# A Mamba-2 mixer with a ternary FFN: FFN weights read once and quantised by a rounding and a Sign, and the second tile's mixer moved into the first FFN

## The chip, the core and the metric

The kernel runs on one core of a Trainium2 chip. TensorE does the matmuls (with weight loads beside them), VectorE and ScalarE the elementwise work, GpSimd a part of it, and SyncE issues the DMAs. The metric is device time in microseconds; lower is better.

## What is computed

Two layers over u of shape 4 x 1024 x 512, each a residual and a layer norm. The first is a Mamba-2 mixer (16 heads of 64, state 128, a convolution of 4 taps, chunks of the sequence linked by a state), the second a FFN whose three weight matrices are made ternary.

```python
def ternary_quant(w):
    scale = jnp.mean(jnp.abs(w)) + EPS
    q = jnp.clip(jnp.round(w / scale), -1.0, 1.0) * scale
    return w + jax.lax.stop_gradient(q - w)
...
up = jnp.einsum('bsd,ed->bse', x, ternary_quant(W_up))
gate = jnp.einsum('bsd,ed->bse', x, ternary_quant(W_gate))
hidden = jax.nn.silu(up) * gate
return jnp.einsum('bse,de->bsd', hidden, ternary_quant(W_down))
...
x = _layernorm(x + mixer(x))
x = _layernorm(x + ffn(x))
```

Each of the matrices has 512 x 2048 elements. A quantised element is -1, 0 or 1 (times the scale, which the kernel applies later), so it takes the scale, a mean over the whole matrix, before the first element can be quantised.

## The kernel before

The 4096 tokens are cut into 8 tiles of 512, two per sequence, and each tile into 4 chunks of 128. A tile goes through three stages. The **mixer** (steps `mix t, n`, 13 of them): TensorE projects one of ten blocks of 128 channels (12 matmuls, L464), ScalarE takes it out, VectorE convolves it (L835, three operations of two SBUF inputs) and TensorE transposes it (L513). In **phase 2** each chunk takes a chain over all engines: z gates (L464, then tanh on ScalarE L1141), decays (TensorE L550 from masks that GpSimd makes, L1263; exp on ScalarE L1152; VectorE L881, L890), the state (L559, L568, GpSimd L1292, VectorE L900, L912), the product y in two halves (L576), its gate (VectorE L923, L928), a norm (ScalarE Square L1161, GpSimd, ScalarE L1164), a turn (L586), the output projection (L597), the layer norm (`x1_norm`, ScalarE L1178) and the turn of x1 (L606). The **FFN** is up and gate (L616) and down (L625).

Every engine works in order through one list, `PLAN`, of which each takes the steps that concern it; `interleave` mixes lists of steps evenly. The mixer of tile t runs inside the FFN of tile t-1; its first `EARLY` = 6 steps lie in phase 2 of tile t-1, at its end. Semaphores tie the engines together. The PSUM banks come from two rings of four, taken in PLAN's order.

Before the first FFN the weights are prepared. The input projection W_in and W_out are split into two half-precision parts during the mixer of tile 0 and behind it (`inw`, `outw`). GpSimd scales W_out by the norm's weights (L1246) at the start of its program, then clears the convolution's halo (L1252). The three FFN matrices come in 4 pieces each (steps `ffw m, i`, 9 per matrix): for i = 0 to 3 ScalarE takes the absolute sum of a piece (L1083, in place), at i = 4 VectorE sums and spreads for a sum over partitions that TensorE does at i = 5 (L472), and for i = 5 to 8 VectorE compares a piece, loaded a second time, with both thresholds (L765, then L766) and writes fp8. The pieces pass through two buffers of 1 MB, so all three matrices are read twice. These steps are fillers: the first six are mixed with `outw`, the others go in slots of phase 2 of tile 0, up to six per chunk, together with the first six mixer steps of tile 1.

```python
then(v.tensor_scalar(dst, w_stage[:, s, :], lower, None, ALU.is_lt, saturate=False))
v.scalar_tensor_tensor(dst, w_stage[:, s, :], upper, dst, ALU.is_gt, ALU.subtract,
                       saturate=False).then_inc(sem["ffn_q"], 1)
```

## Time and profile before

| | us |
|---|---|
| median of 3 runs (1818.41 to 1818.76) | 1818.47 |
| the profiled execution, its own time | 1820.22 |
| its span, first to last instruction | 1819.0 |
| TensorE busy | 1645.7 (90%) |
| VectorE busy | 1256.7 (69%) |
| ScalarE busy | 701.8 (39%) |
| GpSimd busy | 609.5 (34%) |
| mean granted TensorE clock | 0.96 |

The busy shares are means over stages that differ: in the FFN TensorE is full, in phase 2 a chain of waits runs over all engines, and in the first 250 us the weights are prepared. Rows of the timeline name start, duration, engine, line, operation and shapes; in square brackets is the idle time just before, with what ended it. Several instructions of one kind in a row are one row with a count. The granted clock is a share of 2.4 GHz.

### The profile page before, as it was taken

How to read it: one execution, taken by the hardware profiler on the slowest of the kernel's cores; microseconds unless marked ns; L12 is line 12 of the kernel's file. 1: busy time of each engine (PE TensorE's matmuls, PEld its weight loads, DVE VectorE, ACT ScalarE, POOL GpSimd, SP SyncE). 2: the span in 40 equal slices, each digit the busy share in tenths (PEclk: the TensorE clock that was granted, in tenths of full speed). 3: DMA queues.
4: the chain of work that ended last, by engine and by line, in shares of the span. 5: the costliest groups of instructions: out<-in, count | busy, mean ns of one | idle time of the engine just before them, and what ended most of it. 6: DMA issues, size and time to landing. Idle time of an engine off the chain costs nothing.

```text
span 1819.0 us, 22110 instructions
## 1 busy us (share of the span) xinstructions
PE 1645.7 (90%) x8268; PEld 853.6 (47%) x8268; DVE 1256.7 (69%) x2033; ACT 701.8 (39%) x1119; POOL 609.5 (34%) x547
## 2 busy tenths in 40 slices
PE   4468879998999999999899989999999998999898
PEld 2234434545444544455444544445544554455443
DVE  5787796776767677577757777576775777666544
ACT  5733443334433354333533344333533335333322
POOL 2145510464023720265004640247103560056400
PEclk9768789999999999999999999999999999989999
DMA  5144420001000010001000010000100000000000
GB/s 198 64 157 157 155 82 1 1 24 41 7 1 12 18 41 1 1 18 45 9 1 6 24 35 7 1 16 15 41 1 1 18 24 7 1 1 24 12 1 23
DMA packets 26826, 58.65 MB, mean 32 GB/s; under 512 B 5728, under 2 KB 6240, under 8 KB 24672
## 3 DMA queue, kind: packets, MB, share of 16 engines
q1 hardware_dynamic: 26720, 57.24, 9.3%
q8 instruction: 66, 1.08, 0.2%
q14 instruction: 40, 0.33, 0.1%
HBM read 48.85 MB, written 8.39 MB: 31 GB/s over the span
## 4 chain that ended last, share of the span: by engine, by line
PE 45%; DVE 27%; issue 9%; ACT 8%; POOL 6%; DVEq 0%; POOLq 0%; ACTq 0%
PE psF L616 21%; PE psM L464 8%; PE psF L625 7%; DVE work L890 4%; DVE work L835 3%; POOL S L1292 2%; PE psF L597 2%; DVE work L923 2%; ACT work L1161 2%; DVE work L881 2%; PE psF L550 2%; DVE work L928 1%; PE psM L597 1%; DVE st L943 1%; PE psM L586 1%
## 5 line engine op out<-in xcount | busy, mean ns | idle before, releaser
L1263 POOL TENSOR_TENSOR work<-a,tri_le 128x1024 f16<-128x1024 f16 x128 | 258.5, 2043 | 592.1 <-PE psM L513 534.6
L616 PE MATMUL psF<-x1T,Wup 128*128 128x512 f16 x1024 | 244.2, 382 | 13.9 <-DVE work L972 12.5
L616 PE MATMUL psF<-x1T,Wgate 128*128 128x512 f16 x1024 | 243.3, 381 | 0.0
L464 PE MATMUL psM<-uTs,Win 128*128 128x512 f16 x960 | 226.5, 390 | 7.1 <-DVE Win L719 2.6
L625 PE MATMUL psF<-Wdown,hid 128*128 128x512 fp8e4 x1024 | 229.1, 379 | 0.4 <-DVE hid L982 0.4
L464 PE MATMUL psM<-Win,uTs 128*128 128x512 f16 (+1 forms) x1152 | 206.8, 330 | 3.5 <-DVE work L923 3.5
L982 DVE TENSOR_TENSOR hid<-work,hid 128x512 f16<-128x512 f32 x128 | 111.1, 868 | 138.3 <-ACT hid L1194 138.3
L835 DVE SCALAR_TENSOR_TENSOR work<-work,cw 128x512 f32<-128x512 f32 x240 | 179.8, 749 | 5.7
L1203 ACT ACTIVATE work<-psF,wsc 128x512 f32<-128x512 f32 x128 | 87.3, 687 | 215.7 <-PE psF L616 205.9
L616 PEld LDWEIGHTS psF<-x1T,Wup 128*128 128x128 fp8e4 x1024 | 100.1, 99 | 129.7 <-DVE work L972 15.9
L616 PEld LDWEIGHTS psF<-x1T,Wgate 128*128 128x128 fp8e4 x1024 | 100.7, 98 | 122.4 <-issue 2.9
L625 PEld LDWEIGHTS psF<-Wdown,hid 128*128 128x128 f16 x1024 | 99.4, 98 | 121.5 <-DVE hid L982 4.2
L464 PEld LDWEIGHTS psM<-uTs,Win 128*128 128x128 f16 x960 | 94.5, 100 | 124.5 <-issue 24.1
L576 PE MATMUL psM<-work 128*128 128x64 f32 x1024 | 135.1, 291 | 14.9 <-issue 6.4
L1314 POOL TENSOR_SCALAR st<-st 128x1 f32<-128x1 f32 x64 | 15.2, 238 | 394.4 <-DVE st L944 394.1
L576 PEld LDWEIGHTS psM<-work 128*128 128x128 f32 x1024 | 132.5, 208 | 27.1 <-issue 17.5
L872 DVE SCALAR_TENSOR_TENSOR work<-work,psM 128x512 f32<-128x512 f32 x64 | 43.9, 686 | 145.4 <-ACT work L1141 145.4
L464 PEld LDWEIGHTS psM<-Win,uTs 128*128 128x128 f16 x1152 | 91.3, 102 | 99.8 <-issue 26.0
L597 PE MATMUL psM<-Wout,work 128*128 128x512 f16 x576 | 128.2, 379 | 0.0
L1194 ACT ACTIVATE hid<-work 128x512 f16<-128x512 f32 x128 | 80.1, 626 | 84.2 <-DVE work L978 83.2
L972 DVE SCALAR_TENSOR_TENSOR work<-work,psF 128x512 f32<-128x512 f32 x128 | 87.0, 680 | 18.5 <-ACT work L1203 18.5
L890 DVE TENSOR_TENSOR work<-work,CBm 128x512 f32<-128x512 f32 x128 | 93.2, 786 | 0.0
(168 smaller groups left out, 2322.2 us busy)
## 6 DMA issues: line engine op xcount, KB each, us to landing
uTf<-in_uT SPq DMA_DIRECT2D x8, 1024.0 KB, 5.6
hid<-in_W_upT SPq DMA_DIRECT2D x8, 1024.0 KB, 4.8
res<-in_u SPq DMA_DIRECT2D x32, 256.0 KB, 2.7
hid<-in_W_gateT SPq DMA_DIRECT2D x8, 1024.0 KB, 4.8
hid<-in_W_downT SPq DMA_DIRECT2D x8, 1024.0 KB, 5.3
out_y<-x SPq DMA_DIRECT2D x32, 256.0 KB, 2.0
hid<-in_W_inT SPq DMA_DIRECT2D x4, 512.0 KB, 8.5
work<-in_W_inT SPq DMA_DIRECT2D x1, 2048.0 KB, 13.6
```

What stands on the lines that cost most here:

```text
L464: i = mm(bank, w if channels_out else x, x if channels_out else w, start=(kd == 0 and wi == ui), stop=(kd == KD - 1 and wi == 1))
L576: i = mm(bank[:, (h - w * HW) * HD:(h - w * HW + 1) * HD], Lm[:, h, :], xdt[:, h * HD:(h + 1) * HD], start=True, stop=True)
L597: i = mm(bank[:, :], yT[:, yi * XT + x, :], Wout[:, wi, x, :], start=(x == 0 and yi == wi), stop=(x == XT - 1 and yi == 1))
L616: ins = mm(bank[:, :], Wm[:, kd, e * P:(e + 1) * P], x1T[:, i, kd, :], start=(kd == 0 and i == 0), stop=(kd == KD - 1 and i == 1))
L625: ins = mm(bank[:, :], hid[:, i, n, c * P:(c + 1) * P], Wdown[:, h * EH + n, :], start=(n == 0 and i == 0), stop=(n == EH - 1 and i == 1))
L835: ins = v.scalar_tensor_tensor(acc[:, r, :], pre[:, s, 1 + tap:1 + tap + T], cw[:, ct, tap:tap + 1], acc[:, r, :], ALU.mult, ALU.add)
L890: v.tensor_tensor(Lq, Lq, CBm[:, :].unsqueeze(1).broadcast_to([P, HQ, P]), ALU.mult).then_inc(sem["L_done"], 1)
L972: v.scalar_tensor_tensor(fp[:, b, :], fth[:, b, :], 1.0, Ub[:, :], ALU.add, ALU.mult).then_inc(sem["ff_p"], 1)
L982: v.tensor_tensor(hid[:, 1, e % EH, :], fh[:, b, :], hid[:, 0, e % EH, :], ALU.subtract).then_inc(sem["hid_lo"], 1)
L1194: act(hid[:, 0, e % EH, :], fh[:, e % 2, :], ACT.Copy).then_inc(sem["hid_hi"], 1)
L1203: act(fth[:, e % 2, :], bank_of["up", t, e][:, :], ACT.Tanh, scale=UP_T).then_inc(sem["ff_tanh"], 1)
L1263: i = g.tensor_tensor(am[:, 2 * grp + part, :].rearrange("p (h i) -> p h i", h=HG), av.unsqueeze(2).broadcast_to([P, HG, P]), tri_le16[:, ...
```

## The change

Four things move.

*Quantisation.* The FFN pieces are loaded once, into four buffers (two new ones, `fst`, and the two old ones). ScalarE's absolute sum now writes its unused output into the fp8 matrix, so that the piece stays. VectorE then multiplies the piece by 1/scale and adds 1.5 x 2^23 in place, which rounds it (one operation of 128x2048, f32 to f32); ScalarE takes the Sign of it less that number and writes fp8. A piece's buffer is loaded with the next matrix once its Sign is done. TensorE's sum over partitions stands in step i = 4, with VectorE's part, not in step 5.

*Opening.* SyncE loads z and two FFN pieces ahead of W_out. GpSimd's scaling of W_out stands behind the halo memset, in step `inw` 12.

*Fillers.* The first five `ffw` steps are mixed into the mixer of tile 0, six into `outw`, and 16, not 21, are left for phase 2.

*Mixer of tile 1.* None of it is left in phase 2 of tile 0; all 13 steps run in FFN 0. Later tiles are as before.

```diff
+        fst = sb("fst", [P, 2, DE])
...
-        w_stage = hid32.rearrange("p (s n) -> p s n", s=2)
+        w_stage = [fst[:, 0, :], fst[:, 1, :], hid32[:, 0:DE], hid32[:, DE:2 * DE]]
...
-            ahead = 1 if early else 0
+            ahead = 1 if t + 1 < NT else 0
...
-        PLAN += interleave(mixer(0)[XT + 1:], inw[16:])
+        PLAN += interleave(mixer(0)[XT + 1:], inw[16:], ffw[:5])
         PLAN += masks(0)
-        PLAN += interleave(outw, ffw[:6])
-        PLAN += phase2(0, [], mixer(1)[:EARLY], ffw[6:])
+        PLAN += interleave(outw, ffw[5:11])
+        PLAN += phase2(0, [], [], ffw[11:])
...
-            PLAN.append(("mix", t, EARLY))
-            PLAN += interleave(mixer(t)[EARLY + 1:], ffn[:-4])
+            began = EARLY if t > 1 else 0
+            PLAN.append(("mix", t, began))
+            PLAN += interleave(mixer(t)[began + 1:], ffn[:-4])
...
             def ffw(m, i):
-                if i == W_PIECES + 1:
-                    weight_sum(3 + m)
+                if i == W_PIECES:
+                    weight_sum(("ffn", m))
...
-                        did(v.tensor_scalar(upper, mean, 0.5, None, ALU.mult))
-                        then(v.tensor_scalar(lower, mean, -0.5, None, ALU.mult))
...
-                    then(v.tensor_scalar(dst, w_stage[:, s, :], lower, None, ALU.is_lt, saturate=False))
-                    v.scalar_tensor_tensor(dst, w_stage[:, s, :], upper, dst, ALU.is_gt, ALU.subtract,
-                                           saturate=False).then_inc(sem["ffn_q"], 1)
+                        then(v.reciprocal(inv, mean))
+                    j = i - W_PIECES - 1
+                    v.tensor_scalar(w_stage[j], w_stage[j], inv, ROUNDER, ALU.mult,
+                                    ALU.add).then_inc(sem["ffn_round"], 1)
...
-                    act(w_stage[:, s, :], w_stage[:, s, :], ACT.Abs,
+                    se.wait_ge(sem[f"ffn_in{i}"], 16 * (m + 1))
+                    if m == 2:
+                        se.wait_ge(sem["abs_out"], XH)
+                    act(mats[m][:, i * DE:(i + 1) * DE], w_stage[i], ACT.Abs, saturate=False,
                         accum_out=sums[:, m * W_PIECES + i:m * W_PIECES + i + 1]).then_inc(sem["abs_ffn"], 1)
+                elif i > W_PIECES:
+                    j = i - W_PIECES - 1
+                    se.wait_ge(sem["ffn_round"], m * W_PIECES + j + 1)
+                    se.wait_ge(sem["abs_ffn"], m * W_PIECES + j + 1)
+                    se.wait_ge(sem["consts"], 1)
+                    act(mats[m][:, j * DE:(j + 1) * DE], w_stage[j], ACT.Sign, bias=NO_ROUNDER,
+                        saturate=False).then_inc(sem["ffn_q"], 1)
...
-                for x in range(XT):
-                    row = stageO[x // XH][:, x % XH, :]
...
+            def inw(i):
+                if i == N_IN + 1:
+                    for x in range(XT):
+                        row = stageO[x // XH][:, x % XH, :]
...
+                load(z_stage, W_in_v[:, :, 0:DI]).then_inc(sem["z_in"], 16)
+                load_ffn(0, 0)
+                load_ffn(0, 1)
                 rows = W_outT.rearrange("(i x p) d -> i p x d", p=P, x=XH)
                 for i in range(2):
                     load(stageO[i], rows[i]).then_inc(sem[f"wout_in{i}"], 16)
-                load(z_stage, W_in_v[:, :, 0:DI]).then_inc(sem["z_in"], 16)
...
+                if m:
+                    sy.wait_ge(sem["ffn_q"], W_PIECES * (m - 1) + j + 1)
+                elif j >= 2:
                     sy.wait_ge(sem["win_lo"], N_IN)
```

GpSimd at its start. `x` and `x1T` hold W_out on its way in, `nw` the norm's weights. Before:

```order
L1240 CAST tri_le<-tri_le 128x128
L1241 CAST tri_gt<-tri_gt 128x128
L1246 TENSOR_TENSOR x<-x,nw 128x512 x4
L1246 TENSOR_TENSOR x1T<-x1T,nw 128x512 x4
L1252 MEMSET halo 128x30
L1263 TENSOR_TENSOR work<-a,tri_le 128x1024 x4
```

After the change:

```order
L1249 CAST tri_le<-tri_le 128x128
L1250 CAST tri_gt<-tri_gt 128x128
L1264 MEMSET halo 128x30
L1258 TENSOR_TENSOR x<-x,nw 128x512 x4
L1258 TENSOR_TENSOR x1T<-x1T,nw 128x512 x4
L1275 TENSOR_TENSOR work<-a,tri_le 128x1024 x4
```

The memset has moved ahead of the eight scalings.

ScalarE in phase 2 of tile 0, between the z tanh and exps of chunk 1 and its norm. L1178 is `x1_norm` of chunk 0, L1186 the turned x1, L1161 and L1164 the norm of y. Before:

```order
L1141 ACTIVATE work<-psM,sc 128x512
L1152 ACTIVATE work<-psF 128x512 x4
L1178 ACTIVATE x<-x,st 128x512
L1186 ACTIVATE x1T<-psM 128x4x128
L1161 ACTIVATE work,st<-work 128x1024
L1164 ACTIVATE work<-work,st 128x1024
L1083 ACTIVATE hid,wsc<-hid 128x2048
```

After the change (L1149, L1160, L1186, L1194, L1169, L1172 are the same operations, L1091 the Sign):

```order
L1149 ACTIVATE work<-psM,sc 128x512
L1160 ACTIVATE work<-psF 128x512 x4
L1091 ACTIVATE Wgate<-fst,wsc 128x2048 x2
L1091 ACTIVATE Wgate<-hid,wsc 128x2048
L1186 ACTIVATE x<-x,st 128x512
L1194 ACTIVATE x1T<-psM 128x4x128
L1169 ACTIVATE work,st<-work 128x1024
L1172 ACTIVATE work<-work,st 128x1024
L1091 ACTIVATE Wgate<-hid,wsc 128x2048
```

Three Signs of Wgate now stand ahead of `x1_norm` of chunk 0, and the fourth behind the norm.

TensorE around the first up projection (L616 before, L626 after, of tile 0), from chunk 3's turn of y (L586, L596) on. L464 and L474 on `uTs,Win` are the mixer's projections of tile 1, L513 and L523 its transposes. Before:

```order
L586 MATMUL psF<-ident,work 128x128 x8
L464 MATMUL psM<-uTs,Win 128x512 x12
L513 MATMUL psM<-ident,BT 128x128 x4
L597 MATMUL psF<-Wout,work 128x512 x24
L464 MATMUL psM<-uTs,Win 128x512 x24
L513 MATMUL psM<-ident,work 128x128 x4
L606 MATMUL psF<-ident,x 128x128 x4
L464 MATMUL psM<-uTs,Win 128x512 x12
L513 MATMUL psM<-ident,work 128x128 x4
L464 MATMUL psM<-Win,uTs 128x16 x48
L464 MATMUL psM<-uTs,Win 128x512 x12
L513 MATMUL psM<-ident,work 128x128 x4
```

After the change:

```order
L596 MATMUL psF<-ident,work 128x128 x8
L607 MATMUL psF<-Wout,work 128x512 x24
L616 MATMUL psF<-ident,x 128x128 x4
L474 MATMUL psM<-uTs,Win 128x512 x24
L626 MATMUL psF<-x1T,Wup 128x512 x8
L626 MATMUL psF<-x1T,Wgate 128x512 x8
L474 MATMUL psM<-uTs,Win 128x512 x12
L626 MATMUL psF<-x1T,Wup 128x512 x8
```

Of tile 1's ten projections two now stand ahead of the first up projection, and eight behind it.

## Rows read from the trace of the kernel before

**Rows 1.** Windows view: us, then busy time of each engine, granted clock, DMA share

```profile
0.00:66.20 66.20, 34.20 (x180) 15.68 (x180) 44.54 (x99) 38.61 (x64) 11.15 (x20) 0.94 0.50 168
...
124.90:225.50 100.60, 80.36 (x345) 45.96 (x346) 77.39 (x95) 42.60 (x60) 59.39 (x40) 0.81 0.44 152
...
266.10:349.60 83.50, 82.67 (x398) 39.15 (x396) 54.56 (x97) 30.18 (x50) 12.07 (x6) 1.00 0.00 1
...
1617.00:1727.30 110.30, 98.06 (x475) 55.57 (x473) 66.20 (x97) 34.70 (x56) 60.90 (x60) 0.92 0.04 15
```

**Rows 2.** Timeline of the opening: start, us, engine, line; in brackets idle before

```profile
21.67 5.21 POOL L1246 TENSOR_TENSOR x<-x,nw 128x512 f32<-128x512 f32 x4 [18.97 <-DMA x<-in_W_outT]
...
26.84 4.03 POOL L1246 TENSOR_TENSOR x1T<-x1T,nw 128x512 f32<-128x512 f32 x4
...
28.23 0.77 ACT L1106 ACTIVATE work<-psM,cb,sc 128x512 f32<-128x512 f32 x1
...
30.97 0.17 DVE L831 COPY work<-halo 128x3 f32<-128x3 f32 x1 [5.99 <-POOL halo L1252]
```

**Rows 3.** Timeline of chunk 0, GpSimd and VectorE, and VectorE of chunk 1

```profile
107.74 4.73 POOL L1263 TENSOR_TENSOR work<-a,tri_le 128x1024 f16<-128x1024 f16 x2 [12.79 <-PE psF L550]
...
108.47 2.25 DVE L881 TENSOR_TENSOR work<-xtok,dts 128x1024 f32<-128x1024 f32 x1
110.64 4.18 DVE L890 TENSOR_TENSOR work<-work,CBm 128x512 f32<-128x512 f32 x4
...
140.00 1.21 DVE L881 TENSOR_TENSOR work<-xtok,dts 128x1024 f32<-128x1024 f32 x1
141.13 2.49 DVE L890 TENSOR_TENSOR work<-work,CBm 128x512 f32<-128x512 f32 x4
```

**Rows 4.** Groups of 0 to 260: busy us, mean ns of one, idle before

```profile
L1083 ACT ACTIVATE hid<-hid 128x2048 f32<-128x2048 f32 x12 | 22.9, 1912 | 5.5 <-DMA hid<-in_W_gateT 4.7 <-DMA hid<-in_W_upT 0.7
...
L766 DVE SCALAR_TENSOR_TENSOR Wup<-hid,wsc,Wup 128x2048 fp8e4<-128x2048 f32 x4 | 10.9, 2735 | 0.1
...
L765 DVE TENSOR_SCALAR Wup<-hid,wsc 128x2048 fp8e4<-128x2048 f32 x4 | 6.0, 1504 | 0.0
...
L1033 ACT ACT_TABLE_LOAD x1 | 1.3, 1283 | 0.8 <-PEq L1432 0.8
```

**Rows 5.** Timeline of ScalarE: the first z tanh of chunk 0

```profile
106.55 1.27 ACT L1141 ACTIVATE work<-psM,sc 128x512 f32<-128x512 f32 x2 [6.03 <-issue]
```

**Rows 6.** Timeline of VectorE: last gate product of chunks, tile 0, then tile 7

```profile
124.14 0.75 DVE L928 SCALAR_TENSOR_TENSOR work<-work,sc 128x512 f32<-128x512 f32 x1
...
154.53 1.07 DVE L928 SCALAR_TENSOR_TENSOR work<-work,sc 128x512 f32<-128x512 f32 x1
...
193.34 0.75 DVE L928 SCALAR_TENSOR_TENSOR work<-work,sc 128x512 f32<-128x512 f32 x1
...
224.69 0.75 DVE L928 SCALAR_TENSOR_TENSOR work<-work,sc 128x512 f32<-128x512 f32 x1
...
1631.95 0.75 DVE L928 SCALAR_TENSOR_TENSOR work<-work,sc 128x512 f32<-128x512 f32 x1
...
1709.18 0.75 DVE L928 SCALAR_TENSOR_TENSOR work<-work,sc 128x512 f32<-128x512 f32 x1
```

**Rows 7.** Timeline of TensorE: chunk 3's gate, mixer steps, last tile's first up projection

```profile
201.09 4.85 PE L464 MATMUL psM<-Win,uTs 128*128 128x512 f16 x12
...
261.86 1.35 PE L464 MATMUL psM<-Win,uTs 128*128 128x16 f16 x48
...
277.45 2.75 PE L464 MATMUL psM<-uTs,Win 128*128 128x512 f16 x12
280.04 0.60 PE L513 MATMUL psM<-ident,work 128*128 128x128 f32 x4
280.48 1.89 PE L616 MATMUL psF<-x1T,Wup 128*128 128x512 f16 x8
...
1727.32 3.17 PE L616 MATMUL psF<-x1T,Wup 128*128 128x512 f16 x7 [1.42 <-DVE x1T L964]
```

More of the change, by code:

```diff
@@ L215, in build @@
         turned = [0] + list(range(2, CT))
+        mats = [Wup[:, :, :].rearrange("p k n -> p (k n)"), Wgate[:, :, :].rearrange("p k n -> p (k n)"),
+                Wdown[:, :, :].rearrange("p k n -> p (k n)")]
         def heads(v, n):
@@ L376, in build @@
         }
+        sums_at = {("setup",): "x", ("inw", N_IN + 4): "z", ("outw", 3): "out",
+                   **{("ffw", m, W_PIECES): ("ffn", m) for m in range(3)}}
+        sum_of = {key: n for n, key in enumerate(sums_at[step] for step in PLAN if step in sums_at)}
         holders = {id(psM): [], id(psF): []}
@@ L743, in outw @@
                     v.scalar_tensor_tensor(lo, src, tmp[2], hi, ALU.mult, ALU.subtract).then_inc(sem["wout_lo"], 1)
-            mats = [Wup[:, :, :].rearrange("p k n -> p (k n)"), Wgate[:, :, :].rearrange("p k n -> p (k n)"),
-                    Wdown[:, :, :].rearrange("p k n -> p (k n)")]
             def ffw(m, i):
-                mean, upper, lower = (wsc[:, j + m:j + m + 1] for j in (32, 4, 7))
+                mean, inv = (wsc[:, j + m:j + m + 1] for j in (32, 4))
                 if i == W_PIECES:
@@ L1233, in setup @@
                 own.did(g.memset(minus_half[:, :], -0.5))
+                own.did(g.memset(NO_ROUNDER, -ROUNDER))
                 own.did(g.affine_select(out=ident[:, :], in_=ones[:, :], compare_op=ALU.is_equal, fill=0.0, base=0,
@@ L1324, in ffn_last @@
                 row_scale(t, c, "out_mv", "out_nm")
[L1326 removed]
+            does = dict(setup=setup, inw=inw, mix=mix, mask=mask, xs=xs_,
                         new_state=new_state, skip=skip, rms=rms, project=project_out, ffn_last=ffn_last)
```

83 lines of the change are left out of this document (34 added, 49 removed).

## The prediction

> **What bounds the kernel now.** Read the stages first. The windows view [rows 1] cuts the run at the marks used below. Once FFN 0 runs (266.1 to 349.6), TensorE is busy 82.67 of 83.5 us at full clock: whatever is added there in matmuls is paid in full, and VectorE (54.56) and ScalarE (30.18) have room. Ahead of that TensorE is not the bound: in the chunks of tile 0 (124.9 to 225.5) it is busy 80.36 of 100.6 at a granted clock of 0.81, VectorE 77.39, and the chain of waits walks from engine to engine. The third row to look at is the same piece of work in the last tile (1617.0 to 1727.3): no weights are quantised there and no next tile is mixed, so it gives the pace of four chunks without the work that this change touches. Nothing after the first step of tile 1's chunks (349.6) is changed, so the sum is made at that mark, against the profiled execution (span 1819.0, its own time 1820.22, against the median of 1818.47): a shift there is a shift of the end.
>
> I cut at four marks: the dense part of mixer 0; VectorE's last gate product (L928) of chunk 0, at 124.14+0.75 = 124.89; the first up projection, at 266.1; the first decay of tile 1, at 349.6 (the edges of the window of FFN 0).
>
> **A. Opening, mixer 0.** GpSimd's halo memset now stands ahead of its scaling of W_out, not behind it. Before, VectorE's first convolution waited 5.99 us for that memset, until 30.97, while ScalarE had its input ready at 28.23+0.77 = 29.00 [rows 2]: 2.0 us gained. But W_out is now loaded behind z and two megabytes of FFN weights, so its scaling, 8 GpSimd operations of two SBUF inputs each, leaves the stretch in which VectorE waited anyway and falls into mixer 0, where VectorE is the dense engine. What that costs is read where the two meet [rows 3]: while two mask products run on GpSimd from 107.74, VectorE's L881 takes 2.25 and its four L890 take 4.18; with GpSimd idle the same pieces take 1.21 and 2.49. VectorE lost 2.73 us, and GpSimd's own pair took 4.73. The operations exclude each other; they do not share. The scaling's second four, with VectorE idle, took 4.03, so 1.01 each [rows 2]: 8 x 1.01 = 8.1 us lost if VectorE never has a gap, none if it always has one. It has none there (44.54 busy of 66.2 with all of the start-up's waits inside [rows 1]). I take 8.1. A = 8.1 - 2.0 = +6.1, bounds -2.0 and +6.1.
>
> The Trainium skill speaks against this move: SBUF — State Buffer, section "SBUF: two separate sides", says that VectorE and GpSimd hold a shared pair of SBUF ports exclusively for a whole instruction, and counts VectorE operations with two SBUF inputs among those that need it. By that rule the convolution (two SBUF inputs) pays the whole 8.1 and A is +6.1; without it A is -2.0. No row here shows a convolution against a long GpSimd operation, so this stays a rival below.
>
> **B. From there to chunk 0's gate product.** Ahead of ScalarE's first z tanh now stand four Signs of Wup and two absolute sums of Wgate; the absolute sums of Wup stood there before. I price a Sign at the absolute value's 1.91 for the same 128x2048 [rows 4]: 6 x 1.91 = 11.5. ScalarE had 6.03 us of idle time just ahead of that tanh [rows 5], so 5.5 reaches it, and I add 2 as each Sign waits for its rounding, the sum over all partitions and W_out's scale in turn: +7.5 (bounds 5.5 and 9.5). Against that, VectorE no longer quantises a Wup piece between the tanh and the gate product (means 1.50+2.74 = 4.2 [rows 4]), and GpSimd's masks have finished, so the 2.73 of rows 3 go. B = 7.5 - 4.2 - 2.7 = +0.6, bounds -1.4 and +2.6.
>
> **C. Chunks 0 to 3 and the tail, to the first up projection.** Before: 266.1 - 124.9 = 141.2, in loops of 30.7, 38.5 and 31.4 and a tail of 40.6 [rows 6, 7]. What goes: the second read and the two-operation quantisation (12 of 1.50 and 12 of 2.74 at most [rows 4] become 12 roundings), and six steps of mixer 1, most of them in the tail. The floor is the last tile: its three loops take 1709.93 - 1632.70 = 77.2, 25.7 each, and its tail 1727.32 - 1709.93 = 17.4 [rows 6, 7].
> On that floor:
> - A rounding writes f32 in place; the nearest row is L765 with the same input and an fp8 output, 1.50 mean, the upper bound L766 at 2.74 [rows 4]. I take 1.3 to 1.5, as L765 too is one input and one output. The VectorE page of the Trainium skill (VectorE: DVE Perf Modes, "The perf-mode tier table") gives 1227 ns for an f32 tensor_scalar of 2048; no row here shows one with an f32 output, and by it the sum would not move.
> - Loop 0: TensorE's sum over all partitions now stands in the same step as VectorE's part of it, ahead of the second z gate, so TensorE waits for it: 2.5. A rounding ahead of the state update: 1.3. Then, the costly one, the order of ScalarE: three Signs of Wgate stand ahead of x1_norm of chunk 0, TensorE turns x1 between the two halves of chunk 1's y product, so the second half waits for rounding, Sign, x1_norm and turn: 1.3+1.9 and about 2.8 for the rest, 6. 25.7+9.8 = 35.5 (bounds 27 and 37).
> - Loop 1: absolute sums of Wdown only, where ScalarE waits: 25.7.
> - Loop 2: before it took 31.4 with the split of u inside. Now two Signs stand ahead of the two z tanhs and a rounding and a Sign ahead of the split: 31.4+2 x 1.9+1.3 = 36.5 (bounds 29 and 38).
> - Tail: 17.4, and mixer 1's first two projections (24 matmuls, 2 x 2.59 [rows 7]) stand ahead of the first up projection, 1.42 of them under a wait that is there anyway: 21.2.
> Sum 35.5+25.7+36.5+21.2 = 118.9. C = 118.9 - 141.2 = -22.3, bounds -38 and -18. If TensorE's clock falls this gets worse (below).
>
> **D. FFN 0.** Before, two of the ten mixer projections lay inside; now eight do. Start to start a projection takes 280.04-277.45 = 2.59 and four transposes 280.48-280.04 = 0.44, the dt projection 1.35 [rows 7]: 6 x 2.59 + 4 x 0.44 + 1.35 = 18.7, with nothing to hide it, since TensorE is the bound of this window [rows 1]. VectorE has 28.9 us of room in the window, and the convolutions of six steps, at about 3 us each, fit under it. D = +18.7, bounds +17 and +22.
>
> The DMA loads halve, and cost nothing either way: a load is issued a whole matrix ahead, behind a Sign, and the residual loads queued behind it on SyncE are used a chunk later.
>
> **Sum.** +6.1 + 0.6 - 22.3 + 18.7 = +3.1: 1818.47 + 3.1 = **1821.6 us**.
>
> **The rivals.**
> - *Covered* (faster): Signs and roundings fall into waits, and the chunks run at the last tile's pace with the split of u (5.7, from 31.4-25.7). C = 77.2+5.7+21.2 - 141.2 = -37, and the sum is 6.1 + 0.6 - 37 + 18.7 = -11.6: 1807. For it: ScalarE is busy 42.6 of 100.6 us in the chunks [rows 1]. Against: it is in order, and three Signs stand ahead of x1_norm. It decides if the rounding ends before GpSimd's state decay does. 25%.
> - *No exclusion for the convolutions*: A = -2.0, sum -2.0 + 0.6 - 22.3 + 18.7 = -5.0: 1813.5. For it: no row of a convolution that was held. Against: rows 3. 15%.
> - *TensorE at the lower clock* (clearly slower): with the mixer steps gone the chunks leave TensorE emptier. A 12-matmul projection took 4.85 there [rows 7] where 2.59 is the full rate: that is the 1.2 GHz level, and the window's grant was 0.81. If gates, turns and the head of FFN 0 run so (about four projections, 2.26 each), +9 on C and D, and the sum is +12.1: 1830.6. It decides where TensorE's waits, not VectorE's, end a loop. 13%.
> - *Sign does not live with tanh and exp*, and the activation table is reloaded around each block of Signs: at least ten reloads, each 1.28 as the one at the start [rows 4]. ScalarE's order after the change has one table load in all, so 2%. The sum would be 3.1 + 12.8 = +15.9: 1834.4.
>
> **How the numbers follow.** The forecast has 45%, with its own range 1817 to 1829. A run tells about 0.2%, 3.6 us, from no change. Of the 45%, 24 lie within that and 21 above. *Covered* is faster. *No exclusion* is 9 faster, 6 the same. The last two are slower. Faster 34%, same 30%, slower 36%. The range goes from *covered* to *lower clock*: 1806 to 1832.
>
> **What would show it.** A: GpSimd's scaling between 30 and 46 us, convolutions of 1.5 us and more beside it, and chunk 0's gate product near 131. If the convolutions stay at 0.75, *no exclusion* holds. B: the first z tanh near 120. C: TensorE's second y half of chunk 1 waiting for x1_norm, x1_norm behind a Sign; z tanh behind Signs in loop 2; the first up projection near 251. If it comes before 240, *covered* holds. D: from there to the first decay of tile 1 about 102 us, TensorE without gaps. Wrong outright would be a first decay of tile 1 that leaves the end of the run unmoved: then something later hides the shift.

## The result: slower by 0.4%

The changed kernel takes 1824.56 us (median; 1823.99 to 1827.29) against 1818.47 of the kernel before (here 5 runs, 1815.72 to 1820.25). The ratio is 1.0038, 95% interval 1.0024 to 1.0052. The forecast was 1821.6 with a range of 1806 to 1832: the measured time is inside the range, and inside the likeliest case's own range of 1817 to 1829. The profiled execution of the changed kernel took 1824.23 us, with a span of 1823.0.

The sum was made at the first decay of tile 1. TensorE's rows of it, before and after:

```profile
349.62 1.89 PE L550 MATMUL psF<-work,tri_gt 128*128 128x512 f16 x8
```

```profile
357.35 1.89 PE L560 MATMUL psF<-work,tri_gt 128*128 128x512 f16 x8
```

It comes 7.7 later. The spans of the two profiled executions differ by only 4.0, since the one of before took 1469.4 us from that mark to its end and the one of after 1465.6, with the same instructions; over the executions shown below that stretch lies between 1464 and 1469. Ahead of the mark, too, one program does not always take the same time. The kernel `warm` of the experiments is the same program as the changed kernel up to the tail, and its profiled execution has loops of 39.5, 26.0 and 38.2 where the changed kernel has 40.6, 26.0 and 36.4, and chunk 0's gate product 1.0 earlier. So the mark, read from one execution of each kernel, shows what an edit does to a microsecond or two, and the timed runs show whether it reaches the end.

The diff also holds two things that the description of the change does not name, a smaller buffer (`dts`, 9 rows for 10) and `dynamic_dma_scratch_size=512`; no run separates them.

The same four marks, in both kernels (us). Loop c runs from the last gate product of chunk c to that of chunk c + 1, the tail from that of chunk 3:

| | before | after | moved | forecast |
|---|---|---|---|---|
| A + B, to chunk 0's last gate product | 124.89 | 128.91 | +4.0 | +6.7 |
| loop 0 | 30.7 | 40.6 | +9.9 | +4.8 |
| loop 1 | 38.5 | 26.0 | -12.5 | -12.8 |
| loop 2 | 31.4 | 36.4 | +5.0 | +5.1 |
| tail, to the first up projection | 40.6 | 24.5 | -16.1 | -19.4 |
| D, FFN 0 | 83.5 | 100.9 | +17.4 | +18.7 |
| sum | | | +7.7 | +3.1 |

On the page of the changed kernel VectorE is busy 1231.3 us, 25 less than before, ScalarE 723.4, 22 more, and TensorE 1644.4, the same: the work went over as the diff says.

The windows view of the changed kernel (us, then busy time of TensorE, its weight loads, VectorE, ScalarE, GpSimd with instructions in brackets, granted clock, DMA share, GB/s), loop 0, the tail and FFN 0:

```profile
128.90:169.50 40.60, 28.70 (x115) 16.06 (x114) 21.78 (x36) 15.68 (x18) 19.61 (x14) 0.75 0.24 85
...
231.90:256.40 24.50, 16.57 (x60) 7.84 (x61) 4.78 (x12) 6.26 (x9) 1.80 (x5) 0.70 0.05 11
256.40:357.40 101.00, 101.00 (x534) 49.42 (x533) 72.36 (x134) 42.59 (x72) 12.06 (x6) 1.00 0.00 1
```

Two things are to be seen. FFN 0 is now TensorE without a gap: what was moved there is paid in full. And the tail, which is shorter by 16.1, has become empty: VectorE works 4.78 of 24.5 us and TensorE is granted 0.70 of its clock. FFN 0 grew by 17.4, more than the tail lost; how much of the tail's loss is the mixer steps' own is shown by `mixer_back` below.

### Where the opening stands

GpSimd's scaling of W_out runs where it was forecast, 31.7 to 42 us. Timeline of GpSimd, changed kernel (start, us, then the instruction):

```profile
31.72 5.38 POOL L1258 TENSOR_TENSOR x<-x,nw 128x512 f32<-128x512 f32 x4 [28.93 <-DMA x<-in_W_outT]
37.06 4.92 POOL L1258 TENSOR_TENSOR x1T<-x1T,nw 128x512 f32<-128x512 f32 x4
```

VectorE beside it, and behind it in the last row:

```profile
31.04 3.71 DVE L836 SCALAR_TENSOR_TENSOR work<-work,cw 128x512 f32<-128x512 f32 x3
34.67 1.52 DVE L851 SCALAR_TENSOR_TENSOR BT<-work 128x512 f32<-128x512 f32 x1
36.12 2.97 DVE L729 SCALAR_TENSOR_TENSOR Win<-hid,wsc,Win 128x512 f16<-128x512 f32 x2
39.01 1.00 DVE L832 COPY work<-halo 128x3 f32<-128x3 f32 x1
40.05 0.96 DVE L834 COPY halo<-work 128x3 f32<-128x3 f32 x1
40.92 3.18 DVE L836 SCALAR_TENSOR_TENSOR work<-work,cw 128x512 f32<-128x512 f32 x3
...
45.09 2.32 DVE L836 SCALAR_TENSOR_TENSOR work<-work,cw 128x512 f32<-128x512 f32 x3
```

A convolution of 2.32 becomes 3.71 and 3.18, and a copy of three columns 0.96. VectorE no longer waits for GpSimd's halo memset, as in [rows 2]; its first convolution starts at 27.87, behind ScalarE.

### Where the chunks stand

The marks that the forecast named, chunk 0's last gate product on VectorE and the first z tanh on ScalarE, both of the changed kernel:

```profile
128.16 0.75 DVE L929 SCALAR_TENSOR_TENSOR work<-work,sc 128x512 f32<-128x512 f32 x1
```

```profile
116.46 1.26 ACT L1149 ACTIVATE work<-psM,sc 128x512 f32<-128x512 f32 x2 [1.16 <-issue]
```

They answer [rows 6] and [rows 5]. The z tanh comes 9.9 later, and the 6.03 us of idle time ahead of it are down to 1.16, as Signs and sums fill them.

Loop 0, TensorE of the changed kernel:

```profile
138.59 0.80 PE L482 MATMUL psM<-spread,ones 128*128 128x128 f32 x2 [5.23 <-DVE spread L660]
139.18 5.27 PE L474 MATMUL psM<-Win,uTs 128*128 128x512 f16 x12
...
163.55 1.11 PE L616 MATMUL psM<-ident,x 128*128 128x128 f32 x4 [6.01 <-ACT x L1186]
```

Two long waits stand in the loop. TensorE waits 5.23 for VectorE's part of the sum of Wgate, and the gate behind it runs at the lower clock level (5.27 for 12 matmuls at a granted clock of 0.50; 2.75 at the higher). Then it waits 6.01 for `x1_norm` (L1186) of chunk 0. What holds each of them, first VectorE, then ScalarE:

```profile
134.71 0.69 DVE L873 SCALAR_TENSOR_TENSOR work<-work,psM 128x512 f32<-128x512 f32 x1 [5.59 <-ACT work L1149]
135.31 1.28 DVE L939 SCALAR_TENSOR_TENSOR work<-psM,work 128x512 f16<-128x512 f32 x2
...
136.69 1.84 DVE L660 TENSOR_SCALAR spread<-ident,wsc 128x128 f32<-128x128 f32 x1
...
158.53 2.22 DVE L767 TENSOR_SCALAR hid<-hid,wsc 128x2048 f32<-128x2048 f32 x1
```

```profile
132.11 1.90 ACT L1084 ACTIVATE Wgate<-hid 128x2048 fp8e4<-128x2048 f32 x1
...
160.79 2.00 ACT L1091 ACTIVATE Wgate<-hid,wsc 128x2048 fp8e4<-128x2048 f32 x1 [4.48 <-DVE hid L767]
162.70 0.80 ACT L1186 ACTIVATE x<-x,st 128x512 f32<-128x512 f32 x1
```

For the first wait, ScalarE's last absolute sum of Wgate (L1084) ends at about 134.1, 0.7 us after TensorE is ready; then VectorE still has the z product (L873) and the turned y (L939) ahead of its part. In the second the chain is rounding, Sign, norm, turn: ScalarE reaches the norm only behind the third Sign, and the Sign waited for the rounding.

The tail, TensorE of the changed kernel:

```profile
235.21 1.97 PE L596 MATMUL psF<-ident,work 128*128 128x128 f32 x8 [4.84 <-ACT work L1172]
237.83 6.32 PE L607 MATMUL psF<-Wout,work 128*128 128x512 f16 x24 [0.65 <-DVE work L939]
248.12 1.12 PE L616 MATMUL psF<-ident,x 128*128 128x128 f32 x4 [3.97 <-ACT x L1186]
249.03 7.56 PE L474 MATMUL psM<-uTs,Win 128*128 128x512 f16 x24
```

It waits 4.84 and 3.97, and each time comes back slower: 24 matmuls take 6.32 and 7.56, where 24 matmuls at the higher level take 5.34. Before, six mixer steps stood in this stretch, most of them in these waits.

### The profile page after: what moved, and what is told of

Same layout as the page of the kernel before. It is cut to its first block, busy times and chain, and to the rows that moved or that the text cites. A ratio compares the mean times of both kernels' runs of the same rounds, so it can differ in the third digit from the quotient of the medians.

```text
span 1823.0 us, 22108 instructions
## 1 busy us (share of the span) xinstructions
PE 1644.4 (90%) x8268; PEld 853.6 (47%) x8268; DVE 1231.3 (68%) x2018; ACT 723.4 (40%) x1131; POOL 601.2 (33%) x548
## 3 DMA queue, kind: packets, MB, share of 16 engines
HBM read 36.26 MB, written 8.39 MB: 24 GB/s over the span
## 4 chain that ended last, share of the span: by engine, by line
PE 48%; DVE 24%; issue 8%; ACT 8%; POOL 6%; DVEq 0%; POOLq 0%; ACTq 0%
PE psF L626 21%; PE psM L474 9%; PE psF L635 7%; DVE work L891 4%; DVE work L836 3%; PE psF L607 2%; PE psM L586 2%; POOL S L1304 2%; DVE work L924 2%; DVE work L882 2%; ACT work L1169 2%; PE psF L560 2%; PE psM L607 1%; DVE work L929 1%; DVE st L944 1%
## 5 line engine op out<-in xcount | busy, mean ns | idle before, releaser
L626 PE MATMUL psF<-x1T,Wup 128*128 128x512 f16 x1024 | 243.6, 381 | 13.1 <-DVE work L973 11.7
L626 PE MATMUL psF<-x1T,Wgate 128*128 128x512 f16 x1024 | 241.9, 379 | 0.0
L474 PE MATMUL psM<-uTs,Win 128*128 128x512 f16 x960 | 227.2, 391 | 5.9 <-DVE Win L729 2.7
L474 PE MATMUL psM<-Win,uTs 128*128 128x512 f16 (+1 forms) x1152 | 203.1, 326 | 0.1
L626 PEld LDWEIGHTS psF<-x1T,Wup 128*128 128x128 fp8e4 x1024 | 100.0, 98 | 128.2 <-DVE work L973 14.7
L626 PEld LDWEIGHTS psF<-x1T,Wgate 128*128 128x128 fp8e4 x1024 | 100.2, 98 | 121.1 <-issue 0.5
L474 PEld LDWEIGHTS psM<-uTs,Win 128*128 128x128 f16 x960 | 94.9, 100 | 123.9 <-issue 23.5
L873 DVE SCALAR_TENSOR_TENSOR work<-work,psM 128x512 f32<-128x512 f32 x64 | 43.9, 686 | 153.1 <-ACT work L1149 153.1
L586 PEld LDWEIGHTS psM<-work 128*128 128x128 f32 x1024 | 134.6, 211 | 23.4 <-issue 12.0
L586 PE MATMUL psM<-work 128*128 128x64 f32 x1024 | 137.2, 294 | 9.0 <-DVE S L913 3.4
L1326 POOL TENSOR_SCALAR st<-st 128x1 f32<-128x1 f32 x64 | 16.1, 251 | 388.0 <-DVE st L945 387.7
L474 PEld LDWEIGHTS psM<-Win,uTs 128*128 128x128 f16 x1152 | 90.2, 101 | 93.0 <-issue 20.6
L1108 ACT ACTIVATE work<-psM,sc 128x512 f32<-128x512 f32 x80 | 54.5, 681 | 102.3 <-PE psM L474 86.5
## 6 DMA issues: line engine op xcount, KB each, us to landing
fst<-in_W_upT SPq DMA_DIRECT2D x2, 1024.0 KB, 12.2
```

What stands on the lines that cost most here:

```text
L474: i = mm(bank, w if channels_out else x, x if channels_out else w, start=(kd == 0 and wi == ui), stop=(kd == KD - 1 and wi == 1))
L586: i = mm(bank[:, (h - w * HW) * HD:(h - w * HW + 1) * HD], Lm[:, h, :], xdt[:, h * HD:(h + 1) * HD], start=True, stop=True)
L626: ins = mm(bank[:, :], Wm[:, kd, e * P:(e + 1) * P], x1T[:, i, kd, :], start=(kd == 0 and i == 0), stop=(kd == KD - 1 and i == 1))
```

## The experiments

Every row of the table is one kernel; "mark" is the first decay of tile 1 in its profile, and the ratio is against the kernel before, timed beside it. The kernel before had medians of 1816.3 to 1819.6 in the three groups of experiments, so kernels of different groups are compared by their ratios and not by their medians.

| kernel | chunk 0's gate product | loops 0, 1, 2 | tail | FFN 0 | mark | median | ratio (95%) |
|---|---|---|---|---|---|---|---|
| before | 124.9 | 30.7, 38.5, 31.4 | 40.6 | 83.5 | 349.6 | 1818.5 | |
| after | 128.9 | 40.6, 26.0, 36.4 | 24.5 | 100.9 | 357.4 | 1824.6 | 1.0038 (1.0024 to 1.0052) |
| mixer_back | 128.9 | 39.8, 26.0, 39.2 | 29.1 | 86.4 | 349.5 | 1820.8 | 1.0007 (0.9998 to 1.0017) |
| before_moved | 123.6 | 30.7, 39.2, 30.0 | 28.4 | 100.9 | 352.8 | 1822.0 | 1.0027 (1.0016 to 1.0039) |
| sum_later | 129.0 | 33.7, 26.0, 36.4 | 24.6 | 100.9 | 350.6 | 1817.7 | 0.9995 (0.9986 to 1.0005) |
| norm_first | 129.0 | 34.7, 29.7, 36.4 | 25.0 | 100.9 | 355.7 | 1822.9 | 1.0022 (1.0013 to 1.0032) |
| no_scale | 123.5 | 40.1, 26.0, 38.2 | 25.4 | 100.9 | 354.2 | 1819.6 | 1.0005 (0.9996 to 1.0014) |
| scale_early | 125.2 | 40.0, 26.0, 38.2 | 25.2 | 100.9 | 355.7 | 1825.9 | 1.0048 (1.0032 to 1.0064) |
| warm | 127.9 | 39.5, 26.0, 38.2 | 22.0 | 100.9 | 354.5 | 1824.6 | 1.0029 (1.0016 to 1.0042) |
| three | 125.6 | 33.7, 26.0, 39.3 | 29.1 | 86.4 | 340.1 | 1806.4 | 0.9942 (0.9927 to 0.9957) |
| three_four | 124.1 | 33.7, 26.0, 36.4 | 29.8 | 91.7 | 341.7 | 1810.9 | 0.9967 (0.9954 to 0.9980) |
| late_sum_split | 125.8 | 33.7, 26.0, 35.5 | 32.3 | 86.4 | 339.5 | 1808.6 | 0.9948 (0.9933 to 0.9963) |
| order_all | 125.1 | 28.6, 29.4, 34.5 | 31.8 | 86.4 | 335.7 | 1804.7 | 0.9933 (0.9914 to 0.9952) |

Theory: the loss has three causes, each of its own: the mixer steps that had been hidden in the tail, TensorE's sum ahead of the gate in loop 0, and the scaling beside mixer 0. The rivals were that the edits only move a wait to another place.

### The mixer move, taken back and made alone

`mixer_back` is the changed kernel with the six steps in phase 2 again:

```diff
-        PLAN += phase2(0, [], [], ffw[11:])
+        PLAN += phase2(0, [], mixer(1)[:EARLY], ffw[11:])
...
-            began = EARLY if t > 1 else 0
+            began = EARLY
```

> The changed kernel with the first six mixer steps of tile 1 put back into phase 2 of tile 0; everything else as changed. FFN 0 (first up projection to tile 1's first decay) falls from 100.9 to 83.5 us in both theories. Theory 'were hidden': the six steps fit into the waits at the end of phase 2, the tail (chunk 3's last gate product to the first up projection) goes from 24.5 to about 25.4, which is the tail of the kernel before, 40.6, less the four quantisations of 3.55 and the sum of 1.0 that stood in it; the median falls by 16.5 to about 1808. Theory 'exposed either way': VectorE's six convolutions of 3.3 stand on the tail's path, the tail goes to about 40, the median stays at 1823 to 1825.

FFN 0 falls by 14.6 (100.9 to 86.4; 83.5 had been expected, but TensorE now waits early in it for VectorE, which is still busy with the small operations behind the dt projection). The tail grows by 4.6 and loop 2 by 2.8. The mark comes 7.9 earlier, and the ratio falls from 1.0038 to 1.0007. Neither number that was expected (1808, 1823 to 1825) came out; the direction is that of "were hidden". TensorE of `mixer_back` in the tail:

```profile
232.27 5.34 PE L474 MATMUL psM<-uTs,Win 128*128 128x512 f16 x24
238.10 1.09 PE L596 MATMUL psF<-ident,work 128*128 128x128 f32 x8 [0.49 <-ACT work L1172]
...
243.87 5.34 PE L607 MATMUL psF<-Wout,work 128*128 128x512 f16 x24 [0.77 <-DVE work L939]
```

The wait for the norm falls from 4.84 to 0.49, and the granted clock of the tail is 1.00.

`before_moved` makes the move alone, on the kernel before:

```diff
-            ahead = 1 if early else 0
+            ahead = 1 if t + 1 < NT else 0
...
-        PLAN += phase2(0, [], mixer(1)[:EARLY], ffw[6:])
+        PLAN += phase2(0, [], [], ffw[6:])
...
-            PLAN.append(("mix", t, EARLY))
-            PLAN += interleave(mixer(t)[EARLY + 1:], ffn[:-4])
+            began = EARLY if t > 1 else 0
+            PLAN.append(("mix", t, began))
+            PLAN += interleave(mixer(t)[began + 1:], ffn[:-4])
```

> The kernel before with the mixer move alone: no step of tile 1's mixer in phase 2 of tile 0, all in FFN 0. FFN 0 goes from 83.5 to 101. Theory 'the move is a loss by itself': the tail, 40.6 before, keeps four quantisations (14.2) on VectorE and falls only to 27 to 30, loop 2 falls by up to 3; first decay of tile 1 4 to 6 later than 349.6, median about 1823.5. Rival 'the move is neutral, the loss is the quantisation's': VectorE was full in the tail, which falls to 23 to 25; first decay of tile 1 within 1.5 of 349.6.

The tail falls to 28.4, FFN 0 rises to 100.9, the mark comes 3.2 later: a loss by itself, though a little under the 4 to 6. (Chunk 0's gate product came 1.3 earlier in this execution, in a stretch where both kernels are the same program; from there on the loss is 4.5.) The ratio is 1.0027. TensorE of `before_moved`:

```profile
230.27 1.97 PE L587 MATMUL psF<-ident,work 128*128 128x128 f32 x8 [9.59 <-ACT work L1165]
...
244.60 1.11 PE L607 MATMUL psF<-ident,x 128*128 128x128 f32 x4 [5.70 <-ACT x L1179]
245.51 6.55 PE L465 MATMUL psM<-uTs,Win 128*128 128x512 f16 x24
```

The steps leave, and TensorE waits 9.59 and 5.70 where they stood. The windows of the tail tell why the move costs less here, first of the kernel before, then of `mixer_back`:

```profile
225.50:266.10 40.60, 29.79 (x176) 15.46 (x175) 37.42 (x61) 17.82 (x30) 5.82 (x5) 0.87 0.28 91
```

```profile
233.90:263.10 29.20, 26.99 (x179) 13.88 (x177) 21.98 (x48) 17.25 (x28) 3.15 (x5) 1.00 0.04 10
```

With the old quantisation VectorE is busy 37.42 of the 40.6 us, and taking the six convolutions out shortens the tail by 12.2; the move costs 3.2. With the new one VectorE is busy 21.98 of 29.2 with the steps inside, and taking them out shortens the tail by only 4.6; the move costs 7.9. The other half of the change (quantisation and opening, `mixer_back`) moves the mark by -0.2 alone.

### The sum over all partitions, behind the gate

`sum_later` moves TensorE's step, and the PSUM bank that it takes with it:

```diff
             def ffw(m, i):
-                if i == W_PIECES:
+                if i == W_PIECES + 1:
                     weight_sum(("ffn", m))
```

> The changed kernel with TensorE's sum over all partitions of a FFN matrix back in step 5, behind the z gate and the decays of chunk 1, not ahead of them. Theory 'order': the 5.2 us in which TensorE waited for VectorE's spread ahead of the second half of chunk 1's gate go, chunk 0's loop falls from 40.6 to about 36, the median by 5 to about 1819.5. Rival 'shifted': the roundings and the Signs start as much later, x1_norm of chunk 0 behind them too, and the loop stays at 40.6 and the median within 1.5 of 1824.6. Rival 'clock': the wait goes but the gate stays at the lower clock (5.3 us for 12 matmuls): loop 38.5, median 1822.5.

Loop 0 falls by 6.9, the mark by 6.7, the ratio from 1.0038 to 0.9995: more than the theory's 5. (Against the loop 0 of `warm`, 39.5, it is 5.8.) TensorE of `sum_later`:

```profile
133.32 2.75 PE L474 MATMUL psM<-Win,uTs 128*128 128x512 f16 x12
...
156.78 1.12 PE L616 MATMUL psM<-ident,x 128*128 128x128 f32 x4 [6.03 <-ACT x L1186]
```

The gate starts at 133.32, not at 139.18, and takes 2.75, not 5.27: the wait cost its own 5.2 and the clock of what followed it. The second wait (6.03) stays as it was, so the two are independent.

### `x1_norm` ahead of the third Sign

```diff
-                spare(filler)
+                if c != 1:
+                    spare(filler)
                 if not last:
                     plan.append(("mask", t, c + 1, 0))
...
-                spare(filler, 2 if c >= NC - 2 else 1)
+                spare(filler, 2 if c >= 1 else 1)
```

> The changed kernel with the second rounding and Sign block of Wgate (step ffw 1,7) moved behind the y product of chunk 1, so that x1_norm of chunk 0 no longer stands behind the third Sign. Theory 'order': TensorE turns x1 about 6 us earlier (its wait of 6.0 for x1_norm goes), chunk 0's loop falls from 40.6 to about 35, the median to about 1819. Rival 'ScalarE or VectorE is full': the rounding and the Sign only move into the next wait and chunk 1's loop grows by as much; median within 1.5 of 1824.6.

Half of each. Loop 0 falls by 5.9, as the theory has it, and loop 1 gives 3.7 back; the mark comes 1.7 earlier, which is no more than executions differ, and the interval of the ratio overlaps that of the changed kernel. TensorE and ScalarE of `norm_first`:

```profile
157.46 0.63 PE L617 MATMUL psM<-ident,x 128*128 128x128 f32 x4 [0.64 <-DVE S L914]
...
167.98 1.97 PE L597 MATMUL psM<-ident,work 128*128 128x128 f32 x8 [5.16 <-ACT work L1173]
```

```profile
167.84 3.88 ACT L1092 ACTIVATE Wgate<-hid,wsc 128x2048 fp8e4<-128x2048 f32 x2
```

The 6.01 are gone (0.64), a new wait of 5.16 stands ahead of the next turn, and two Signs in a row now stand ahead of the next z tanh, which begins at 171.63.

### The scaling of W_out, left out and early

`no_scale` leaves the scaling out:

```diff
-                        g.tensor_tensor(row, row, nw[:, x:x + 1].broadcast_to([P, D]),
-                                        ALU.mult).then_inc(sem["wout_nw"], 1)
+                        g.memset(spare8[:, x:x + 1], 0.0).then_inc(sem["wout_nw"], 1)
```

> The changed kernel without GpSimd's scaling of W_out by the norm's weights (left out; GpSimd clears one column in its place), so that VectorE has mixer 0 to itself. Theory 'exclusion': the convolutions and copies that took 6.2 us longer beside the scaling fall back (the three convolution steps of 3.71 and 3.18 to 2.32) and chunk 0's gate product comes about 6 us earlier, at 123; the median falls to about 1818.5. Rival 'absorbed': later waits of mixer 0 and of the weight preparation take the 6 us up; chunk 0's gate product moves by less than 2, median within 2 of 1824.6.

VectorE of `no_scale`, the same instructions as above:

```profile
31.21 2.32 DVE L837 SCALAR_TENSOR_TENSOR work<-work,cw 128x512 f32<-128x512 f32 x3
33.44 0.68 DVE L852 SCALAR_TENSOR_TENSOR BT<-work 128x512 f32<-128x512 f32 x1
34.04 1.54 DVE L730 SCALAR_TENSOR_TENSOR Win<-hid,wsc,Win 128x512 f16<-128x512 f32 x2
```

Chunk 0's gate product comes at 123.5, 5.5 earlier: the exclusion is real, and the opening absorbs little of it. At the mark 3.2 of it are left, as loop 2 takes 38.2, not 36.4, and the tail 25.4, not 24.5. But `warm` has a loop 2 of 38.2, too, with nothing changed ahead of it, so that this part need not be the edit's. The ratio falls from 1.0038 to 1.0005.

`scale_early` keeps the scaling and undoes its place:

```diff
-                if i == N_IN + 1:
+                if i == 3:
                     for x in range(XT):
...
-                load(z_stage, W_in_v[:, :, 0:DI]).then_inc(sem["z_in"], 16)
-                load_ffn(0, 0)
-                load_ffn(0, 1)
                 rows = W_outT.rearrange("(i x p) d -> i p x d", p=P, x=XH)
                 for i in range(2):
                     load(stageO[i], rows[i]).then_inc(sem[f"wout_in{i}"], 16)
+                load(z_stage, W_in_v[:, :, 0:DI]).then_inc(sem["z_in"], 16)
+                load_ffn(0, 0)
+                load_ffn(0, 1)
```

> The changed kernel with W_out loaded ahead of z and the FFN pieces again and GpSimd's scaling of it at once behind the halo memset, so that it begins near 19 to 22 us, not at 31.7. Theory 'exclusion': most of it falls before VectorE's first convolution (27.9); chunk 0's gate product comes 3 to 5 us earlier than 128.9, the first decay of tile 1 2 to 4 earlier than 357.4, the median 1821 to 1822. Rival 'absorbed or paid elsewhere': z and the FFN pieces land later and ScalarE's sums of them wait; chunk 0's gate product stays within 1.5 of 128.9, or comes later.

GpSimd's scaling begins at 21.32, and chunk 0's gate product comes 3.7 earlier, as expected. At the mark 1.7 are left, where 2 to 4 had been expected, and the timed runs show nothing of it: the interval of the ratio overlaps that of the changed kernel. Alone the edit is not a gain that these runs can show.

### Surplus matmuls in the tail's waits

```diff
+                    if k == NC - 1 and w == 0:
+                        bank = take("yt", k, w)
+                        for _ in range(10):
+                            mm(bank[:, :], Wout[:, 0, 0, 0:P], Wout[:, 0, 0, :], start=True, stop=True)
                     pe.wait_ge(sem["y_norm"], k + 1)
...
+                if k == NC - 1:
+                    bank = take("xt", k)
+                    for _ in range(8):
+                        mm(bank[:, :], Wout[:, 0, 0, 0:P], Wout[:, 0, 0, :], start=True, stop=True)
                 pe.wait_ge(sem["x1_norm"], k + 1)
```

> The changed kernel, with TensorE given 10 and 8 surplus 128x512 matmuls on W_out in the two waits at the end of phase 2 of tile 0 (4.8 and 4.0 us, ahead of the turn of y and of x1 of chunk 3); their results are overwritten. Theory 'the emptied tail lost the clock': the output projection behind the first wait falls from 6.32 to about 5.34, the two mixer projections behind the second from 7.56 to about 5.34; the tail falls from 24.5 to 21 to 22, the first decay of tile 1 comes 2.5 to 3.5 earlier than 357.4. Rival 'not the clock': 24 matmuls keep 6.3 and 7.6, or the surplus ones hold up the turns and the tail stays or grows.

TensorE of `warm`:

```profile
229.84 4.08 PE L596 MATMUL psF<-Wout 128*128 128x512 f16 x10
...
237.05 6.89 PE L611 MATMUL psF<-Wout,work 128*128 128x512 f16 x24 [1.07 <-DVE work L947]
243.78 1.89 PE L620 MATMUL psF<-Wout 128*128 128x512 f16 x8
247.91 0.66 PE L624 MATMUL psF<-ident,x 128*128 128x128 f32 x4 [2.24 <-ACT x L1194]
248.40 5.34 PE L474 MATMUL psM<-uTs,Win 128*128 128x512 f16 x24
```

The second half of the theory holds: with 8 surplus matmuls in the wait the two mixer projections take 5.34, not 7.56. The first half does not: the 10 ran mostly at the lower level themselves (0.41 each), and the output projection behind them took 6.89 at a granted clock of 0.77. The tail falls to 22.0, by 2.5, about the 2.2 of those two projections; at the end it can't be told from the changed kernel (the intervals overlap).

### Put together

`three` joins `sum_later`, `mixer_back` and `scale_early`.

> The changed kernel with three edits of this study at once: the sum over all partitions back in step 5, the first six mixer steps of tile 1 back in phase 2 of tile 0, and W_out loaded and scaled early. If the costs are independent, the gains at the first decay of tile 1 add: 6.7 and 7.9 by the runs with one edit each, and 2 to 4 for the early scaling; it comes at 339 to 341, and the median is 1806 to 1809, faster than the kernel before. If they overlap (the same waits of TensorE), it comes at 345 or later and the median is 1812 or more.

The mark comes 17.3 earlier than in the changed kernel; 6.7 + 7.9 + 1.7 from the single edits make 16.3. They add, to within what executions differ, and the median is 1806.4, 0.6% below the kernel before.

`three_four` leaves only four steps in phase 2, none of them ahead of chunk 3's y product:

```diff
-        PLAN += phase2(0, [], mixer(1)[:EARLY], ffw[11:])
+        PLAN += phase2(0, [], mixer(1)[:4], ffw[11:])
...
-            began = EARLY
+            began = EARLY if t > 1 else 4
...
-                if last:
+                if last and t:
                     spare(early)
```

> As the run with three edits, but only four mixer steps of tile 1 in phase 2 of tile 0, all of them behind chunk 3's y product, where TensorE waited 4.8 and 4.0 us in the changed kernel. Theory 'only the waits hide steps': loop 2 stays at 36.4 (39.2 with six steps, of which one stood ahead of the y product), the tail is 24 to 27, FFN 0 about 91; the first decay of tile 1 is 1 to 3 us earlier than with six. Rival 'each step in the tail is free': it is about 5 later, two projections more in FFN 0.

The first theory falls: the mark is 1.6 later than with six steps, the median 4.5 higher. The rival's 5 did not come either. Loop 2 does stay at 36.4, but the tail is 29.8 with two steps less in it. Two projections behind the y product take 7.58 where they take 5.34 with six: the step that stood ahead of the y product in loop 2 is not all cost. With it the two halves of that product take 1.90 and 1.90, without it 3.64 and 3.51: with it TensorE is back at the higher level before the tail. And four steps leave a wait of 3.19 for `x1_norm`, behind which 24 matmuls take 7.77.

`late_sum_split` and `order_all` build on `three`. The edit of `late_sum_split`:

```diff
-                spare(filler, 2 if c >= NC - 2 else 1)
+                spare(filler)
...
                 plan.append(("turn_y", t, c))
-                spare(filler)
+                if c != NC - 2:
+                    spare(filler)
...
+                if ahead and c == NC - 2:
+                    plan.append(("u_split", t + 1))
                 spare(filler)
-                if ahead and c == NC - 2:
-                    plan.append(("u_split", t + 1))
                 plan.append(("project", t, c))
```

> The run with three edits, with two more moves in the loop of chunk 2: tile 1's split of u ahead of the Sign of Wdown that stood in front of it, and the sum of Wdown behind the z gate and decays of chunk 3 (TensorE waited 4.75 for it, and 6.7 for the split). Theory 'order': loop 2 falls from 39.3 to 33 to 35, chunk 3's tail keeps 29 to 31; first decay of tile 1 at 334 to 337, median 1801 to 1804. Rival 'pushed into the tail': the Signs of Wdown that now fall behind stand in front of the turn of y there, the tail grows by as much; first decay of tile 1 at 339 to 341.

The rival held: loop 2 falls by 3.8, the tail grows by 3.1, and the mark (339.5) is where it was. The wait of 6.7 for the split is 0.30. A wait of 2.36 for `x1_norm`, which now stands behind a Sign of Wdown, takes a part of its place. TensorE of `late_sum_split`:

```profile
205.32 1.13 PE L579 MATMUL psM<-work,Btok 128*128 128x512 f32 x2 [0.30 <-DVE x L954]
```

`order_all` adds the first block of the diff of `norm_first` (no filler at the head of loop 1), and every later filler comes one slot later.

> The run late_sum_split, with x1_norm of chunk 0 no longer behind the third Sign of Wgate: every later step of the preparation one slot later, one Sign a slot (in the run norm_first two Signs in one slot cost 3.7 in loop 1). Theory 'order': loop 0 falls from 33.7 to 28 to 29, loop 1 stays at 26 to 27; first decay of tile 1 at 329 to 332, median 1796 to 1799. Rival 'ScalarE is full': loop 1 or the tail grows by 3 or more and it is within 2 of late_sum_split.

Loop 0 falls to 28.6, as the theory had it, and loop 1 grows to 29.4, as the rival had it. The mark (335.7) is 3.8 earlier than in `late_sum_split`: neither the theory's 329 to 332 nor within 2. The windows view of `order_all`, loop 0:

```profile
125.10:153.70 28.60, 24.70 (x124) 13.49 (x122) 20.75 (x34) 13.71 (x18) 18.66 (x14) 0.99 0.24 83
```

Loop 0, 40.6 us at a clock of 0.75 in the changed kernel, is 28.6 at 0.99. The median is 1804.7, 0.7% below the kernel before (ratio 0.9914 to 0.9952); it can't be told from `three`, whose interval overlaps it. Both are faster than the kernel before and than the changed kernel.

## Why the prediction was right, and which term was not

**What held.** The sign, though it was given little more than even chances (36% slower, 34% faster), and the large terms. D was 17.4 for a forecast of 18.7: TensorE full, 101.00 of 101.00. The 0.8 us in which TensorE was idle in FFN 0 before (82.67 of 83.5) are most of the difference. Loops 1 and 2 came within 0.3 us. In loop 2 that is partly luck: the Signs stand ahead of the z tanhs and the split as forecast, but TensorE also waited 4.76 there for the sum of Wdown, which is in no term of loop 2, and the same program has a loop 2 of 38.2 in `warm`. The Signs took 2.00 for 1.91, the roundings 1.27 alone, and there is one table load. In loop 0 `x1_norm` stands behind rounding and Sign, for which the forecast had 6 us: TensorE waited 6.01, though the rounding took 2.22 there, beside GpSimd, and not 1.3. That the last tile's pace is the floor was right where nothing waits (loop 1: 26.0 for 25.7).

**C, loop 0: mis-sized, and the step that failed.** The forecast took 2.5 for the sum that TensorE does ahead of the second z gate. It is worth 6.9 (`sum_later`; 5.8 by the loop of `warm`). What was left out is who stands ahead of VectorE's part: ScalarE's last absolute sum, then in VectorE's order the first z product of chunk 1 and the turned y of chunk 0, so it begins only at 136.5; then the spread, 0.29 alone, took 1.84 beside GpSimd; and the gate behind the wait ran at the lower clock. A sum that moves one step up moves past a gate on TensorE, and the price is the other engine's place in its order, not the length of the sum.

**C, the tail: 24.5 for 21.2.** The floor was taken from the last tile, and there the first of the two waits is not empty. TensorE of the kernel before, last tile:

```profile
1708.08 3.62 PE L625 MATMUL psF<-Wdown,hid 128*128 128x512 fp8e4 x16
1713.26 1.09 PE L586 MATMUL psF<-ident,work 128*128 128x128 f32 x8 [1.56 <-ACT work L1164]
1715.42 5.34 PE L597 MATMUL psF<-Wout,work 128*128 128x512 f16 x24 [1.07 <-DVE work L938]
```

The down matmuls of the tile before stand in it, and tile 0 has none. The second wait came as in the last tile (3.97 for 4.03), but the clock did not: 6.32 and 7.56 for two times 24 matmuls that take 5.34 at the higher level, together 3.2. That the missing down matmuls are the cause of the 6.32 is not shown: the 10 surplus ones of `warm` did not bring the higher level back. That was the rival *TensorE at the lower clock*, held at 13% for +9; it came in part: 3.2 here and 2.5 in loop 0's gate make 5.7.

**A: right in kind, too large.** The convolutions are held, so *no exclusion* falls. The rows above show VectorE 6.15 longer ((3.71-2.32) + (1.52-0.68) + (2.97-1.54) + (1.00-0.16) + (0.96-0.17) + (3.18-2.32)), and leaving the scaling out gave 5.5. The forecast took 8.1, as if VectorE stood still for the whole of GpSimd's 8 x 1.01. Why it lost 1.9 less is not shown. GpSimd lost, too: its eight took 10.30, 2.2 more than alone. The first convolution came 3.4 earlier, at 27.87 and not 31.25, where the forecast had 2.0 for the halo memset; but in `mixer_back`, `norm_first` and `warm`, the same program up to there, it comes at 28.69, 28.72 and 28.01, so up to 0.9 of that is the execution. A is then 5.5 - 3.4 = +2.1 or up to 0.9 more, and B = 4.0 - A = +1.9 or as much less, inside its bounds.

The Trainium skill (SBUF — State Buffer, "SBUF: two separate sides") says that the one that starts first holds the shared ports for the whole instruction and the other blocks. The rows agree: a copy that takes 0.16 alone took 0.96 to 1.00 beside the scaling, about the 1.01 of one GpSimd operation, and both engines lost time.

**The errors cancel in part, and that is luck.** A and B were 2.7 too high, D 1.3 too high, C 8.6 too low. So a forecast within 3 us of the median rests on terms that were less good than it: C, 127.5 - 141.2 = -13.7, lies outside its bounds by 4.3. (The ends of its parts add up to -38.3 and -19.3, not to -38 and -18.)

**What the runs add.** The forecast summed the mixer move as a gain in the tail and a price in FFN 0, and did not ask what it is worth by itself. Alone it costs 3.2 on the kernel before and 7.9 on the new quantisation. The quantisation, with its opening, is worth nothing alone (`mixer_back`), because its gains (loop 1, tail) are lost again to the place of the sum and of the scaling; with these two put back it is worth 0.6% (`three`).

*Covered* held in loop 1 only. The reads of HBM fell from 48.85 to 36.26 MB; what that alone is worth, no run here tells.
